# The last two query tiles of an attention and mixture-of-experts block on a path of their own, with one ring for the experts' tiles and a fourth slot of exponentials

**Profile.** How to read it: one execution, slowest core, us unless ns; L and a number is a source line. 1 busy time by engine, 2 the same in 40 slices (tenths; PEclk the granted TensorE clock), 3 DMA queues, 4 the chain that set the end, 5 groups by cost and what they waited for, 6 DMA issues and landing times. The chain is left out here.

```text
span 762.5 us, 12242 instructions
## 1 busy us (share of the span) xinstructions
PE 681.3 (89%) x3944; PEld 307.2 (40%) x3944; DVE 550.9 (72%) x1235; ACT 447.7 (59%) x873; POOL 254.9 (33%) x440
## 2 busy tenths in 40 slices
PE   3498998999999999999999999999999999996255
PEld 1242333325434545444345354445344354344124
DVE  7468787887688888886778888877778888312244
ACT  1223675765676757746677858465677766872211
POOL 3435211304123267235223355144232261333301
PEclk9998999999999999999999999999999999998578
DMA  8454232060031334134031414531310500301030
GB/s 201 117 95 83 37 65 48 15 161 6 3 56 26 101 120 98 34 130 71 12 65 47 145 34 82 163 68 22 40 39 22 174 2 6 133 11 35 14 126 14
DMA packets 59535, 51.83 MB, mean 68 GB/s; under 512 B 12080, under 2 KB 55888, under 8 KB 58448
## 3 DMA queue, kind: packets, MB, share of 16 engines
q1 hardware_dynamic: 59472, 51.06, 27.7%
HBM read 39.61 MB, written 8.01 MB: 62 GB/s over the span
## 5 line engine op out<-in xcount | busy, mean ns | idle before, releaser
L981 DVE TENSOR_REDUCE nmx<-psM 128x1 f32<-128x512 f32 (+3 forms) x608 | 377.0, 658 | 87.0 <-PE psM L765 70.0
L670 ACT ACTIVATE pT<-psS 128x512 f32<-128x512 f32 x576 | 317.5, 596 | 158.8 <-PE psS L788 153.3
L765 PE MATMUL psM<-KT,QT 72*128 72x512 bf16 (+3 forms) x768 | 214.2, 337 | 3.6 <-DVE nmx L981 1.9
L788 PE MATMUL psS<-QT,KT 128*128 128x512 bf16 x576 | 195.3, 386 | 3.6 <-ACT pT L670 2.3
L799 PE MATMUL psO<-pT,vx 128*32 128x512 f32 x1152 | 153.7, 606 | 0.0
L597 POOL TENSOR_TENSOR hs<-hg,cb 128x512 f32<-128x512 f32 x63 | 79.4, 1271 | 141.9 <-DVEq L1079 82.7
L765 PEld LDWEIGHTS psM<-KT,QT 72*128 72x128 bf16 x768 | 72.6, 101 | 99.3 <-DVE nmx L981 68.2
L761 PE MATMUL psM<-tri,identb 128*128 128x128 bf16 (+2 forms) x352 | 90.2, 256 | 5.0 <-DVE nmx L981 3.2
L788 PEld LDWEIGHTS psS<-QT,KT 128*128 128x128 bf16 x576 | 56.0, 98 | 76.4 <-ACT pT L670 47.9
L849 PEld LDWEIGHTS psY<-w,hs 128*128 128x128 f32 x512 | 72.5, 196 | 22.3 <-issue 16.0
L849 PE MATMUL psY<-w,hs 128*128 128x128 f32 x512 | 74.6, 281 | 7.2 <-DVE hs L1096 6.3
(11 more groups left out here) (127 smaller groups left out, 558.1 us busy)
## 6 DMA issues: line engine op xcount, KB each, us to landing
cb<-c_scr SPq DMA_DIRECT2D x8, 2304.0 KB, 8.6
QT<-q_scr SPq DMA_DIRECT2D x144, 64.0 KB
q_scr<-qp SPq DMA_DIRECT2D x8, 384.0 KB, 2.5
KT<-KT SPq DMA_DIRECT2D x8, 288.0 KB
o_scr<-osb SPq DMA_DIRECT2D x128, 18.0 KB
xt<-x SPq DMA_DIRECT2D x8, 256.0 KB, 3.5
xr<-x SPq DMA_DIRECT2D x8, 256.0 KB, 3.1
oT<-o_scr SPq DMA_DIRECT2D x8, 256.0 KB, 3.3
```

The lines of the kernel that those rows point to most:

```text
L670: nc.scalar.activation(pT[:, n % SLOTS, :, QC * r:QC * (r + 1)], psS[:, r % 2, :].rearrange("p (h t) -> p h t", h=H), ACT.Exp, scale=float ...
L765: m = mm(ps[:, j, :], QT[0:ROW_MAX, h, P * i:P * (i + 1)], KT[0:ROW_MAX, b % 2, 0, lo:hi], start=not diagonal, stop=True, skip_group_check ...
L788: mm(psS[:, r % 2, :].rearrange("p (h t) -> p h t", h=H), KT[:, b % 2, v, P * kt:P * (kt + 1)], QT[:, :, t0:t0 + QC], start=True, stop=Tru ...
L981: v.tensor_reduce(cut[:, heads[0]:heads[-1] + 1], psM[:, n % 2, 0:len(heads) * (hi - lo)].rearrange("p (h k) -> p h k", h=len(heads)), AX. ...
```

**Timings so far.**

- time, median of 3 runs: 767.23 us (762.06 to 767.27)
- the profiled execution: 764.29 us, span 762.5 us
- PE busy: 681.3 us (89%)
- DVE busy: 550.9 us (72%)
- ACT busy: 447.7 us (59%)
- POOL busy: 254.9 us (33%)
- mean granted TensorE clock: 0.964 of full speed

**Task.**

```python
x = x + layernorm(attn(layernorm(x)))    # 16 query heads of size 8, one key/value head, RoPE, causal
x = x + layernorm(moe(layernorm(x)))
# moe, for n = 4096 tokens:
probs = softmax(xf @ router_w)                       # 8 experts
topw, topi = top_k(probs, 2); combine = scatter(topw)  # (n, 8)
h = silu(einsum('nd,edf->nef', xf, w1)); ye = einsum('nef,efd->ned', h, w2)
routed = einsum('ne,ned->nd', combine, ye)
shared = silu(xf @ gate) * (xf @ up) @ shared_down
out = routed + sigmoid(xf @ shared_gate_w) * shared
```

**Patch.** The last unit now has two tiles instead of four (tiles 4 and 5 of the last batch). The last two tiles of the last batch (6 and 7) take the new items D, Q, E and W, one tile at a time, with tokens on partitions. `f_split` transposes the attention's output on PE and divides it by the denominators on DVE. The norms of these tiles use DVE and one POOL power. The experts run in groups of four, four, and the shared one, in the PSUM banks of the maxima (`psM`) and the scores (`psS`). Their outputs are summed on DVE with the combine weight as a scalar per partition. For all other units the buffers `th`, `hg`, `hs` and `shd` become one ring `hb` of five tiles, worked on in place; the last unit no longer has two banks of `psS` for its hidden tiles but, like the others, the one bank `psH`. The number of slots of exponentials (`pT`) goes from 3 to 4. The order strings of all engines are new. `f_top` has the steps of `o_top`, for one tile. The diff is cut to its core; the other items only take their unit's length from a list.

```diff
-SLOTS = 3
-NU = 2 * B
+SLOTS = 4
+RING = 5
+F_GROUPS = [(0, 1, 2, 3), (4, 5, 6, 7), (8,)]
...
+A_BEFORE = [sum(n for _, _, n in A_UNITS[:u]) for u in range(len(A_UNITS) + 1)]
+NU = len(O_UNITS)
 LAST_U = NU - 1
...
-            st["A"] += [(n, b, c) for n in ("a_turn", "a_q", "a_qs", "a_sum", "a_hi", "a_rest", "a_mid", "a_lo", "a_send")]
...
+    for f in range(len(F_TILES)):
+        st["D"] += [(x, f, 0) for x in ("f_split", "f_aT", "f_proj", "f_ag2", "f_x1", "f_ag3", "f_n3", "f_turn")]
+        st["Q"] += [(x, f, 0) for x in ("f_rt", "f_ex", "f_top")]
+        st["E"] += [("f_h", f, g) for g in groups]
+        st["W"] += [("f_y", f, g) for g in groups] + [(x, f, 0) for x in ("f_ag4", "f_out", "f_store")]
...
-        YYSVOMMSHMSMSVMMSSYMYMSMSHMMSSVMMSSYMSYSVTSHSSVHSSYYSHSSVSHSSVSHSSVSSSSYYSSVSSHSSVSSYYSSVSSVSSHSSVSS
-        YSYSVSSHYVYHYYYYHYYYYHYYOOOHHOHHHYYHYYHYYHYYHYYHYYYYYYYY""",
+        AAKAKAKAAKMMMMMMTMMMAMMKMMMMMSMSMSMSMMVMMTMAMMAMMKMMTMMMMMMSMSMSMSMSMSVMMSSMSMSVTMMSSMSMSVMMSSMAMMSS
...
+        HMMSSVMMSSHMSMSVMMSSHMMSSVMMSSHMMSSVMMSSYMMSSYMMSSMOMSMSTVVMMSSYMSYMSMSHMSMSVVMMSSYMSMYMSSMVMMSSHSSM
+        YMSMYMSMOMMSSOHMSMSVVVSYOMYMSMSYSHMMSSYVTSSHSSYHSSYVVHSSDSHDSSYDYHSSVSYSYSVSSDHQEESSVOSSHSSVSESWSWSY
+        WYSSVSSVSSYYOSHOSSVSYYVHDYYHOYYDHDYYHYYYHYYYHHDQEHEEHYYYHWWHYWYHYYYHY""",
...
-        th = sb("th", [P, SLOTS, BANK])
-        hg = sb("hg", [P, SLOTS, BANK])
-        hs = sb("hs", [P, SLOTS, BANK])
-        shd = sb("shd", [P, BANK])
+        hb = sb("hb", [P, RING, BANK])
...
+        f_room = KT[:, B % 2, :, :].rearrange("p v t -> p (v t)").bitcast(F32).rearrange("p (n t) -> p n t", t=P)
+        at, aTf, yf, xrf, x1f, xh2f, x2Tf, acc, zf = [f_room[:, NF * n:NF * (n + 1), :] for n in range(9)]
...
-        def hidden_bank(u, j):
-            return (psS[:, j % 2, :], 2) if u == LAST_U else (psH[:, :], 1)
+        def hidden(u, e):
+            return hb[:, (G * u + e) % RING, 0:P * O_UNITS[u][2]]
+        F_BANKS = [psM, psS]
+        def f_bank(f, k):
+            return F_BANKS[f][:, k % 2, :]
+        def f_hidden(g):
+            return hf[:, F_GROUPS[g][0]:F_GROUPS[g][-1] + 1, :].rearrange("p e t -> p (e t)")
+        def weights(e, n):
+            return cb[:, n * e:n * (e + 1), :].rearrange("p i t -> p (i t)")
...
+            def f_store(f, _, used):
+                b, i = F_TILES[f]
+                sp.wait_ge(s["f_out"], after(f + 1))
+                sp.sem_inc(s["passed"], 1)
+                sp.dma_start(ob[b, :, i], zf[:, f, :]).then_inc(s["f_stored"], 16)
...
-            def o_w(b, ce, used):
-                c, e = ce
-                u = 2 * b + c
+                pool.wait_ge(s[f"xr_loaded{u % 2}"], after(16 * (u // 2 + 1)))
+                pool.tensor_tensor(x1[:, u % 2, 0:n, :], xr[:, u % 2, 0:n, :], y[:, 0:n, :], ALU.add).then_inc(s["x1_done"], 1)
+            def o_w(u, e, used):
+                n = O_UNITS[u][2]
                 k = G * u + e
                 if u != LAST_U:
                     pool.wait_ge(s["cb_done"], after(16 * (u + 1)))
-                    pool.wait_ge(s["ye_ps"], after(k - SLOTS + 1))
                     pool.wait_ge(s["hg_done"], after(k + 1))
-                    pool.tensor_tensor(hs[:, e % SLOTS, :], hg[:, e % SLOTS, :], cb[:, e, :],
-                                       ALU.mult).then_inc(s["hs_done"], 1)
+            def root(n, ve_sem, done, rs_sem):
+                pool.wait_ge(s[ve_sem], after(done + 1))
+                pool.tensor_tensor(frs[:, n:n + 1], fve[:, n:n + 1], half_pow[:, 0:1], ALU.pow).then_inc(s[rs_sem], 1)
...
+            def f_evac(b, i, used):
+                if (b, i - 2) in F_TILES:
+                    act.wait_ge(s["x_written"], after(turn_of["f_split", F_TILES.index((b, i - 2)), 0] + 1))
+                else:
+                    act.wait_ge(s[f"o_written{i % 2}"], after(N_OW * b + 16 * NR * (i // 2)))
+                act.wait_ge(s["pv_done"], after(NSTEP * b + END_OF_TILE[i]))
+                copy(osb[:, i % 2, :], psO[:, :], ACT.Copy).then_inc(s["o_evac"], 1)
+            def f_aT(f, _, used):
                 act.wait_ge(s["x_written"], after(used + 1))
-                copy(x2T[:, c, :], psX[:, :], ACT.Copy).then_inc(s["x_read"], 1)
+            def f_ex(f, _, used):
+                act.wait_ge(s["f_ls"], after(f + 1))
+                copy(exf[:, f, :], rtf[:, f, 0, :], ACT.Exp).then_inc(s["f_ex"], 1)
+                copy(egf[:, f:f + 1], lgf[:, f, E:G], ACT.Exp, scale=-1.0).then_inc(s["f_ex"], 1)
+            def f_h(f, g, used):
+                n = P * len(F_GROUPS[g])
+                act.wait_ge(s["fy_ps"], after(3 * (f - 1) + g + 1))
+                act.wait_ge(s["fh_ps"], after(3 * f + g + 1))
+                copy(f_hidden(g), f_bank(f, g)[:, 0:n], ACT.Tanh, scale=0.5).then_inc(s["f_th"], 1)
...
+            def o_h(u, e, used):
+                t = slice(0, P * O_UNITS[u][2])
                 if e <= E:
-                    act.wait_ge(s["sg_done"], after(G * u + e - SLOTS + 1))
+                    act.wait_ge(s["ye_ps"], after(G * u + e - RING + 1))
                     act.wait_ge(s["h_written"], after((G + 1) * u + e + 1))
-                    copy(th[:, e % SLOTS, :], hidden_bank(u, e)[0], ACT.Tanh, scale=0.5).then_inc(s["th_done"], 1)
...
-            def o_h(b, ce, used):
-                c, j = ce
-                u = 2 * b + c
-                bank, n = hidden_bank(u, j)
+                pe.transpose(psX[0:G * n, 0:P], cmb[:, 0:G * n], ident[:, :]).then_inc(s["x_written"], 1)
+            def o_h(u, j, used):
+                t = slice(0, P * O_UNITS[u][2])
                 w = w1[:, j, :] if j < E else wgu[:, C * (j - E):C * (j - E + 1)]
                 if j == 0:
 
-                    pe.wait_ge(s["x_read"], after(turn_of["o_turn", b, c] + 1))
-                    if u == LAST_U:
-                        pe.wait_ge(s["exp_done"], after(NQ * B))
-                pe.wait_ge(s["h_read"], after((G + 1) * u + j + 1 - n))
-                mm(bank, w, x2T[:, c, :], start=True, stop=True).then_inc(s["h_written"], 1)
+                    pe.wait_ge(s["x_read"], after(turn_of["o_turn", u, 0] + 1))
+                pe.wait_ge(s["h_read"], after((G + 1) * u + j))
+                mm(psH[:, t], w, x2T[:, u % 2, t], start=True, stop=True).then_inc(s["h_written"], 1)
 
...
+            def f_split(f, _, used):
+                b, i = F_TILES[f]
+                pe.wait_ge(s["x_read"], after(used))
+                pe.wait_ge(s["o_evac"], after(NT * b + i + 1))
+                for j in range(HR):
+                    t = pe.transpose(psX[:, P * j:P * (j + 1)], osb[:, i % 2, P * j:P * (j + 1)], ident[:, :])
+                t.then_inc(s["x_written"], 1)
+            def f_aT(f, _, used):
+                pe.wait_ge(s["x_read"], after(turn_of["f_split", f, 0] + 1))
+                pe.wait_ge(s["x_read"], after(used))
+                pe.transpose(psX[:, 0:P], at[:, f, :], ident[:, :]).then_inc(s["x_written"], 1)
+            def f_proj(f, _, used):
+                pe.wait_ge(s["x_read"], after(turn_of["f_aT", f, 0] + 1))
+                pe.wait_ge(s["x_read"], after(used))
+                mm(psX[:, 0:P], aTf[:, f, :], wo[:, :], start=True, stop=True).then_inc(s["x_written"], 1)
+            def f_turn(f, _, used):
+                pe.wait_ge(s["x_read"], after(used))
+                pe.wait_ge(s["f_xh2"], after(f + 1))
+                pe.transpose(psX[:, 0:P], xh2f[:, f, :], ident[:, :]).then_inc(s["x_written"], 1)
+            def f_rt(f, _, used):
+                pe.wait_ge(s["x_read"], after(turn_of["f_turn", f, 0] + 1))
+                pe.wait_ge(s["x_read"], after(used))
+                mm(psX[:, 0:G], x2Tf[:, f, :], wr[:, :], start=True, stop=True).then_inc(s["x_written"], 1)
+            def f_h(f, g, used):
+                if g == 0:
+                    pe.wait_ge(s["x_read"], after(turn_of["f_turn", f, 0] + 1))
+                    if f == 0:
+                        pe.wait_ge(s["m_max"], after(NPIECE * B))
+                    else:
+                        pe.wait_ge(s["exp_done"], after(NQ * B))
+                elif g == 2:
+                    pe.wait_ge(s["fh_read"], after(4 * f + 1))
+                for j in range(len(F_GROUPS[g])):
+                    m = mm(f_bank(f, g)[:, P * j:P * (j + 1)], w1[:, F_GROUPS[g][j], :] if g < 2 else wgu[:, 0:C],
+                           x2Tf[:, f, :], start=True, stop=True)
+                if g == 2:
+                    m = mm(f_bank(f, g)[:, P:2 * P], wgu[:, C:2 * C], x2Tf[:, f, :], start=True, stop=True)
+                m.then_inc(s["fh_ps"], 1)
+            def f_y(f, g, used):
+                if g == 2:
+                    pe.wait_ge(s["f_acc"], after(G * f + 4))
+                pe.wait_ge(s["fh_read"], after(4 * f + (2, 4, 4)[g]))
+                for j in range(len(F_GROUPS[g])):
+                    e = F_GROUPS[g][j]
```

(200 more changed lines are left out.)

677 lines of the change are left out of this document (351 added, 326 removed).

**Effect.** Run time went down by 3.3%.

The change brought the kernel from 767.25 us (762.06 to 767.46, 4 runs) to 740.46 us (738.8 to 744.92, 4 runs). The ratio is 0.9674, with a 95% interval from 0.9641 to 0.9707. The profiled execution took 738.8 us with a span of 737.0 us; before it was 764.29 us with 762.5 us.

What follows compares the result with a forecast made beforehand. PE bounds the kernel up to the last scores, then a serial chain sets the end. Tail about 40 us instead of 75, less some 6 us delay: about -29 us, 767 to 738 us, 718 to 757 in 8 of 10 cases.

Steps and rivals of the forecast that it cites:

- The step that carried the forecast: Behind the last scores: a serial chain of one four-tile unit sets the end; splitting it cuts the tail from 75 to about 40 us.
- evacuation to projection: Tile 7's chain in the tail: without its DRAM passes this stretch should fall from 15 to about 5 us.
- projection to router: Tile 7's chain in the tail: with one tile per step this stretch should fall from 17 to about 10 us.
- router to the end: Tail: router to hidden tile falls from 17.6 to about 3 us; experts and last norm stay near 20 us.
- Router to weights: Tile 7's chain in the tail: the 17.6 us from router to hidden tile should fall to about 3 us.
- the stretch from the weights to the end: Tail: experts and last norm stay near 20 us, as the two-tile unit and unit ahead still need PE and one psH bank.
- The delay of the last scores: Among the last scores, where PE is full: work of tile 6 and the two-tile unit delays them by some 6 us.
- The rival of the forecast: Body: new fixed orders make PE wait, 5% or 30 us more, about 772 us; chance of over 1% slower 0.06.
- Slot and ring: Fourth slot of exponentials and ring of tiles: expected to bring nothing measurable.

**Why the prediction was right.**

**The main cause.** The gain is the tail behind the last scores, 41.7 us instead of 74.7, and what shortens it is the path of the last two tiles with tokens on partitions. With these two tiles put back into a unit of four, and the slot, the ring and the new orders kept, the kernel took 766.37 us, 1.0013 times the time before (0.9989 to 1.0038): nothing was left of the gain. With the last unit split in two but its DRAM passes kept it took 761.04 us, 0.9959 times (0.9926 to 0.9992). So smaller pieces that start earlier brought about 3 us of 27 with the orders they had, and the new path the rest, about 22. Better orders could move this border: in the profiled execution of the split, two waits that its orders made add up to 7.8 us, and without both its span would be 748.5 us, as an estimate. Even then 11.5 us of the 25.5 us between the spans before and after need the new path. How its share divides more closely is not shown.

A rival is TensorE's granted clock, which was 0.50 of 2.4 GHz (the level of 1.2 GHz) from 700 to 720 us before, where PE had stood idle for 4.93 us ahead of the projection, and is 0.98 there now. In the old tail the projection, the transposes and the router of the last unit took 2.05, 1.09 and 1.87 us; the same groups earlier in that trace, at full clock, took 1.05 (611.56 us), 0.63 (628.24) and 0.96 (629.80). That is 2.4 us of the chain, an estimate: a part of the 33 us, and not its cause.

**The step that carried the forecast held.** It said that the end is set by a serial chain of one unit, about 75 us behind the attention, and that the change would make it about 40. Its terms, forecast and measured: evacuation to projection 5 us, measured 6.8 (15.1 before); projection to router 10, measured 8.0 (17.1 before); router to the end 3 + 20, measured 26.9 (42.6 before). One round trip of the output through DRAM, put back into the new path, lengthened evacuation to projection by 4.1 us, so the way through DRAM is a real part of the first term. But it is not all: the second term has no DRAM in it and lost 9.1 us. There a norm of a unit takes four POOL instructions and a pass on ACT per tile, and a norm of a single tile one POOL instruction of 0.55 us and DVE. How much of the whole path's gain each of these carries was not tried one by one.

One station came out other than forecast. Tile 7's last store is issued at 731.76 us, 21.6 us after its router. The span ends with tiles 4 and 5, whose last store is issued at 734.69 us. The forecast had most of their path under the last scores and their experts within the last 20 us, but not that they would end last. One wait shows how the two chains met: the next hidden tile of tiles 4 and 5 had to wait on PE for a gating that stood behind tile 7's routing on DVE.

```profile
718.91 1.15 PE L957 MATMUL psH<-x2T,w 128*128 128x256 f32 x2 [2.53 <-DVE hb L1246]
```

So the tail of 41.7 us agrees with the 40 us of the forecast partly by luck.

**What was mis-sized.** Router to weights was put at 3 us because no pass to DRAM is left of the 17.6 us before. But that stretch was not all DRAM: in the trace of the kernel before, the weights were complete on DVE 6.8 us after the router (726.69 against 719.91 us), and only then went to be transposed, stored and spread. With the change the weights of tile 7 were ready 8.4 us after its router (718.53 against 710.12 us). The two last steps, before and after:

```profile
726.51 0.18 DVE L1062 SCALAR_TENSOR_TENSOR cmb<-pr,oh 128x32 f32<-128x32 f32 x1
```

```profile
718.38 0.15 DVE L1358 SCALAR_TENSOR_TENSOR cmf<-rtf 128x8 f32<-128x8 f32 x1
```

The 17 small steps of the routing run one behind the other on DVE, which also gates and weights tiles 4 and 5 in that time. This is the term that failed. It was made good in part by the stretch from the weights to the end, forecast at 20 us and measured at 18.5 (the forecast had it "stay" near 20, while before the first weighted hidden tile stood 25.0 us ahead of the end).

**What came back.** The delay of the last scores was put at 6 us; the evacuation came 7.6 us later. Two kernels with the work of tile 6 among the last scores started their last exponential at 690.7 and 693.5 us; three with the same orders of the body but without that work at 686.9 to 689.2; the kernel before at 685.7. So, from one profiled execution of each, about 4 us is the inserted work, and 1.2 to 3.5 us come from the new orders of the body, which the forecast left out. In one stretch of the profile after, from 200 to 300 us, PE waits 3.3 us for an attention output and 2.2 us for a weighted tile, where before it waited 0.4 us in all:

```profile
PE psX L927 <- POOL aT L656: 3.3, 1, 3.3
PE psY L962 <- POOL hb L671: 2.2, 1, 2.2
```

The rival of the forecast, fixed orders that make PE wait in the body, was thus true in kind and small in size.

**Slot and ring** were forecast to bring nothing measurable. With the old orders, a fourth slot and a ring, the kernel took 0.9990 times its time (0.9962 to 1.0019), and the last exponential started at 685.8 us, against 685.7 before. So a slot was not what ScalarE waited for.

The sum was forecast at 738 us and came out at 740.46.

**What to carry to other kernels.**

When one unit's chain stands alone behind the main loop, much of its price is waits at hand-overs and not work: from 700 to 720 us before the change PE was busy for 3.2 us of 20 and DVE for 3.3. Look at which waits end last there, and give the last tiles a layout in which a weight per row is a scalar per partition, so that nothing has to be transposed through DRAM. Cutting the last unit into smaller pieces alone brought 3 us here, as the last piece still made every hand-over. Count what is pulled in front of the last scores as a possible loss where the bounding engine is full (tile 6's work cost about 4 us here), and add up the steps that stay before putting a stretch down to DRAM.

**What the runs showed of the hardware that was not expected.**

A small DVE instruction with two inputs in SBUF can take as long as the POOL instruction beside it. In the tail after the change, POOL adds two tiles (POOL timeline) while DVE multiplies two tensors of 8 elements per partition (DVE timeline):

```profile
714.80 1.27 POOL L676 TENSOR_TENSOR z<-z,x 128x512 f32<-128x512 f32 x1 [3.19 <-ACT z L703]
714.81 1.28 DVE L1343 TENSOR_TENSOR rtf<-rtf,rank 128x8 f32<-128x8 f32 x1
```

The same line took 0.17 us for tile 6, where no such POOL instruction ran. Here it ended 0.02 us after POOL's. It happened again at 689.03 us to a norm with scalars per row (one 128x128 input, 1.28 us instead of 0.32 to 0.35) and at 690.35 us to a sum of two tiles (1.26 us instead of 0.29), while POOL weighted hidden tiles. A reduction (691.78 us, 0.17 us) and a copy out of PSUM (691.57 us, 0.18 us) were not held in the same stretch. Nor does every POOL instruction hold: beside POOL's power of a 128x4 tile (710.28 us, 1.05 us) a DVE product of 128x256 with both inputs in SBUF (710.58 us) took its usual 0.42 us. The Trainium skill, "GPSIMD Engine Reference", section "Key points", names contention of GpSimd with VectorE instructions that have two inputs in SBUF or run in a mode with two ports. The trace agrees in the rows that were held, and shows the size there: about 1 us each, to the end of the other instruction.

A store to DRAM and the issue of the load that depends on it stood 2.07 us apart for 256 KB (693.17 to 695.24 us, in the changed kernel with a store and a load of the last tile's output put in) and 1.31 us for 9 KB (731.08 to 732.39 us, the combine weights in the kernel with the last unit split in two and its DRAM passes kept). The Trainium skill, "DMA: Bandwidth & Descriptors", section "Anatomy of one DMA — SWDGE (gpsimd) path", puts a transfer issued from GpSimd at 2.0 us and the bytes at 436 GB/s, which would make 2.6 and 2.0 us, an estimate. These were issued from SyncE, and both were faster.
